# Softmax sums scaled on ScalarE, a copy and a quantisation step on GpSimd, and new orders in a cross-attention and FFN kernel

## The chip, the cores and the metric

One core of a Trainium2 chip runs the whole program. The metric is the device time of one execution in microseconds (us). ScalarE is ACT in the profile, VectorE is DVE, GpSimd is POOL, TensorE is PE and the queue of SyncE, which issues all transfers, is SPq.

## The reference

For each of 32 batches of 256 rows by 256 features, the reference computes

```python
x = x + attention(layernorm(x), keys=side, grid=ctx, mask)    # 16 heads of 64
x = x + ffn_fp8(layernorm(x))                                 # 256 -> 256
```

The attention has 256 keys from `side`, which the mask can shut out, and 256 grid keys from `ctx`, which it can't. Queries, keys and values are projections with biases, in float32. `att = softmax(q k^T / 8)` runs over all 512 keys, the output of the 16 heads goes through `Wo` and a bias. The FFN scales its bf16 input, rounds it to float8 e4m3fn, multiplies it by a weight rounded the same way, and adds a bias.

## The kernel before

**Tiling.** The batch is the outer loop: batch 0 and batch 31 are written out, the 30 between run in a loop of each engine. Within a batch there are 16 heads; each head has two query tiles t of 128 rows, so 32 tiles (h, t) of 128x512 scores. Heads go in pairs (2p, 2p+1). Float32 matmuls are made of three products of rounded high and low parts. Projections come in chunks of four heads (`CHUNKS`, L70), each into one of six PSUM banks (`BANK`, L90); each score tile has a bank too (`SCORE_BANK`, L96).

**One tile.** TensorE writes the scores (L970). VectorE's `mins` (L1585) applies the mask and takes the row's extreme into `neg_max`. ScalarE's `exps` (L1168) takes the exponential in place with the row sum in `sums`. For each pair of tiles VectorE's `sscale` (L1594) multiplies two sums by 2^-14, and `recip` (L1600) inverts them. ScalarE's `his16` (L1178) writes the normalised probabilities as float16, VectorE's `los16` (L1607) writes what the rounding left out. SyncE's `turns` (L468) transposes both halves by DMA. The turned tile is widened to float32 by `convs`: tile t = 0 by ScalarE (L1194), tile t = 1 by GpSimd (L697). TensorE's `outputs` (L986) multiplies by the values; ScalarE's `o_los` (L1186) and VectorE's `o_adds` (L1619) add the two halves into `o_t`. Head 0 goes to `o_first` first, since the `Wo` product of the batch before still reads `o_t`; VectorE's `first_head` (L1624) copies it over later.

**Beside the tiles.** GpSimd splits keys and values into high and low parts (L683, L689), adds a bias to x (`copy_x`, L667), scales the FFN's input and finishes the output. `quantise` (L1465 to L1475) rounds to float8 in six steps of 128x512 on VectorE. `copy_keys` (L1153) and `split_his` (L1139) are ScalarE's, `copy_values` (L1515), `split_los` (L1488), `attended` (L1528) and the normalisations VectorE's.

**What sets the order.** Every engine executes a list written out by hand, in order: SyncE from L560, GpSimd from L781, TensorE from L1052, ScalarE from L1334, VectorE from L1817. A semaphore wait holds all that stands behind it on its engine. SyncE's list mixes the transposing DMAs with loads that wait for a buffer: `load_mask` (L393) waits until the pair of heads four heads earlier has had its `mins`, `load_x` (L452) waits for `copy_x`. All waits through `wait_apart` show as L369. Slots are few: four turned tiles, two heads' widened tiles, four heads of sums.

```python
def turns(c, h, t):                                    # SyncE, L461
    wait_apart(sp, "sp", conv_done[t], c.head(h) - 1)  # slot of head h-2 widened
    wait_apart(sp, "sp", lo16_done, c.tile(h, t) + 1)
    sp.dma_start_transpose(pt16[...], p16[...])
def sscale(c, h, t):                                   # VectorE, L1589
    dve.wait_ge(exp_done, c.tile(h, t) + 2)
    V.tensor_scalar(both, both, 1.0 / P_SCALE, None, ALU.mult)
```

Of the kernel before, what the change touches and what calls it, by code (L numbers as in the profile page):

```python
# [30 lines left out]
ALU = mybir.AluOpType  # L31
# [15 lines left out]
TURNING = 2 * QT  # L47
SCORE_SCALE = -1.0 / DK ** 0.5
# [46 lines left out]
}  # L95
SCORE_BANK = {  # L96
# [10 lines left out]
TAIL_BANK = (5, 2)  # L107
# [6 lines left out]
def counted(chunks, kinds, bank=None):  # L114
    return sum(chunk[0] in kinds and bank in (None, BANK[chunk]) for chunk in chunks)


class Batch:
# [55 lines left out]
    def tile(self, h, t):  # L174

        return 2 * QT * self.pair(h) + 2 * t + h % 2

# [7 lines left out]
def xattn_ffn_kernel(nc, x, side_t, ctx_t, mask, wq_t, bq, wk_t, bk, wgk_t, bgk, wv_t, bv, wgv_t, bgv,  # L185
                     wo_t, bo, ffn_w, s_in, s_k, ffn_bias, out):
    with ExitStack() as ctx:
# [86 lines left out]
        conv_done = [sem("conv_done0"), sem("conv_done1")]  # L274
# [117 lines left out]
        def _(sp):  # L392
# [68 lines left out]
            def turns(c, h, t):  # L461
# [3 lines left out]
                if some(c.head(h) - 1):  # L465
                    wait_apart(sp, "sp", conv_done[t], c.head(h) - 1)
# [12 lines left out]
            load_mask(p, 8)  # L479
# [7 lines left out]
            load_mask(p, 9)  # L487
            load_const(v_bias[:, 0, :], row(bv, H * DK), v_bias_loaded)
            load_const(v_bias[:, 1, :], row(bgv, H * DK), v_bias_loaded)
            load_weight("k", 1)  # L490
            load_weight("gk", 1)
            load_weight("q", 1)
            load_weight("q", 2)
            load_weight("v", 1)
            turns(p, 16, 0)
            load_weight("gv", 1)
            turns(p, 17, 0)
# [3 lines left out]
            load_mask(f, 2)  # L501
            turns(p, 16, 1)
            weight_split("k", 1)
            weight_split("gk", 1)
            load_weight("k", 2)
            weight_split("q", 1)
            weight_split("v", 1)
            load_weight("gk", 2)
            turns(f, 1, 1)
            turns(f, 2, 0)  # L510
            turns(f, 3, 0)
# [4 lines left out]
            turns(f, 3, 1)  # L516
            load_mask(f, 3)
            weight_split("k", 2)
            load_weight("gv", 2)
            turns(f, 4, 0)  # L520
            turns(f, 5, 0)
            load_mask(f, 4)
            turns(f, 4, 1)
            load_ctx(f)
            load_x(f)
# [5 lines left out]
            load_mask(f, 5)  # L531
            turns(f, 8, 0)
            load_mask(f, 6)
            turns(f, 9, 0)
            turns(f, 8, 1)
            load_side(f)
# [4 lines left out]
            turns(f, 10, 1)  # L541
            turns(f, 11, 1)
# [5 lines left out]
            turns(f, 14, 0)  # L548
            turns(f, 15, 0)
            weight_split("gk", 2)  # L550
            weight_split("gv", 2)
            sp.dma_start(wo_sb[:], wo_t.rearrange("(t p) n -> p t n", p=P)).then_inc(wo_loaded, 16)
# [3 lines left out]
            load_mask(f, 9)  # L556
            turns(f, 17, 0)
            turns(f, 16, 1)

            def batch(c):  # L560
                turns(c, 1, 1)
                load_mask(c, 2)
                turns(c, 2, 0)
                load_mask(c, 3)
# [27 lines left out]
                turns(c, 12, 0)  # L592
                turns(c, 13, 0)
                turns(c, 12, 1)
                turns(c, 13, 1)
                load_mask(c, 8)
                turns(c, 14, 0)
                turns(c, 15, 0)
                load_mask(c, 9)
                turns(c, 14, 1)  # L600
                turns(c, 15, 1)
                store(c)
                turns(c, 16, 0)
                turns(c, 17, 0)
                turns(c, 16, 1)

# [12 lines left out]
        def _(pool):  # L619
# [71 lines left out]
            def convs(c, h, t):  # L691
                if c.has_head(h):
# [4 lines left out]
                    nc.gpsimd.tensor_scalar(dst, src, 1.0 / P_SCALE, 1.0, ALU.mult, ALU.mult).then_inc(conv_done[t], 1)  # L697
# [24 lines left out]
            kv_hi_of(p, "k1", 0)  # L722
            kv_lo_of(p, "k1", 0)
            kv_hi_of(p, "v0", 0)
            kv_hi_of(p, "v1", 0)
            kv_lo_of(p, "v0", 0)
            kv_hi_of(f, "k0", 1)
            kv_lo_of(p, "v1", 0)
            kv_lo_of(f, "k0", 1)
# [1289 lines left out]
```

## Time and profile before

| | us |
|---|---|
| median of 3 runs | 2677.5 (2676.24 to 2682.42) |
| the profiled execution's own time | 2682.32 |
| its span, first to last instruction | 2679.5 |
| mean granted TensorE clock | 0.973 |
| busy: TensorE / VectorE / ScalarE / GpSimd | 2312.0 / 2431.2 / 2375.2 / 1881.2 |

Busy time of an engine is the time in which it executed at least one instruction; groups of instructions can add up to more, since neighbours overlap. In a row of a group, "busy us, mean ns of one" is followed by the idle time of the engine just before those instructions and who ended it. A wait is named by the instruction that had to wait, then `<-`, then the one that ended the wait.

### The profile page before, as it was taken

Reading aid. Unit: us, or ns where it says so; the run is one execution under the profiler, and the core shown is the slowest. Engines: PE = TensorE matmul, PEld = TensorE weight load, DVE = VectorE, ACT = ScalarE, POOL = GpSimd, SP = SyncE. Lnnn points to the kernel's source line nnn. Section 1 sums busy time; section 2 is a strip of 40 time slices with the busy share of each in tenths; the row PEclk is TensorE's granted clock in tenths of the full one; section 3 lists DMA queues with packets and bytes.
Section 4 is the critical chain, followed back from the end, with each engine's and each line's share of the span. In section 5 each row is a group of like instructions: output and inputs, shape, how many; then the busy total and the mean of one; then the engine's idle time right before and its main releaser. Section 6 shows DMA issues by size and latency. Waiting matters only on the chain.

```text
span 2679.5 us, 65895 instructions
## 1 busy us (share of the span) xinstructions
PE 2312.0 (86%) x16128; PEld 1951.8 (73%) x16128; DVE 2431.2 (91%) x5855; ACT 2375.2 (89%) x4944; POOL 1881.2 (70%) x1987
## 2 busy tenths in 40 slices
PE   6888988888888889988889888899888888888985
PEld 5777777777777777777778767777777777777774
DVE  7889999999998999899999999999999999999995
ACT  6988999889989889898899899899988998988985
POOL 4676767777667777677776777776777766776764
PEclk8999999999999999999999999999999999999997
DMA  7766666666666666666666666666666666666664
GB/s 181 138 130 127 124 133 129 135 126 136 122 131 129 131 127 126 135 126 137 125 137 123 131 127 134 126 125 135 127 135 128 135 122 131 130 131 126 126 131 83
DMA packets 1178191, 347.94 MB, mean 130 GB/s; under 512 B 1106992, under 2 KB 1176624, under 8 KB 1178160
## 3 DMA queue, kind: packets, MB, share of 16 engines
q1 hardware_dynamic: 1178160, 347.59, 64.0%
q8 instruction: 12, 0.20, 0.0%
q14 instruction: 19, 0.16, 0.0%
HBM read 66.40 MB, written 8.39 MB: 28 GB/s over the span
## 4 chain that ended last, share of the span: by engine, by line
DVE 35%; issue 23%; ACT 19%; SPq 9%; PE 7%; DMA 5%; DVEq 1%; ACTq 1%; POOL 1%; POOLq 0%
DVE p L1607 8%; DVE ps_work L1585 6%; ACT ps_work L1168 5%; DMA pt<-p 5%; ACT p L1178 4%; SPq L468 4%; PE ps_work L856 4%; DVE sums L1594 3%; ACT pt L1194 3%; SPq L420 3%; DVE o_t L1619 3%; DVE kv_out L1515 2%; ACT kv_out L1153 2%; ACT q_hi L1139 2%; DVE q_lo L1488 2%
## 5 line engine op out<-in xcount | busy, mean ns | idle before, releaser
L1178 ACT ACTIVATE p<-ps_work,recips 128x512 f16<-128x512 f32 x1024 | 677.9, 690 | 146.7 <-DVE recips L1600 89.2
L1607 DVE SCALAR_TENSOR_TENSOR p<-ps_work,recips,p 128x512 f16<-128x512 f32 x1024 | 736.0, 742 | 65.4 <-ACT p L1178 65.1
L1168 ACT ACTIVATE ps_work<-ps_work,neg_max 128x512 f32<-128x512 f32 x1024 | 677.6, 663 | 52.2 <-DVE neg_max L1585 49.3
L697 POOL TENSOR_SCALAR pt<-pt 128x1024 fp32r<-128x1024 f16 x512 | 549.7, 1074 | 205.9 <-DMA pt<-p 171.4
L1585 DVE CUSTOM_DVE_ANT_1 ps_work<-ps_work,mask_sb 128x512 f32<-128x512 f32 x896 | 604.1, 704 | 48.5 <-PE ps_work L970 28.4
L986 PE MATMUL ps_o<-pt,v_hl 128*128 128x256 f32 x4096 | 609.7, 294 | 29.8 <-DVE o_t L1619 19.4
L986 PEld LDWEIGHTS ps_o<-pt,v_hl 128*128 128x128 f32 x4096 | 529.2, 192 | 122.4 <-issue 66.1
L1194 ACT ACTIVATE pt<-pt 128x1024 fp32r<-128x1024 f16 x512 | 541.1, 1063 | 40.2 <-DMA pt<-p 40.2
L683 POOL TENSOR_SCALAR k_hi<-kv_out 128x512 fp32r<-128x512 f32 x256 | 171.5, 670 | 326.4 <-ACT kv_out L1153 322.6
L970 PE MATMUL ps_work<-k_hi,q_hi 64*128 64x512 f32 x1024 | 257.2, 496 | 166.1 <-ACT kv_out L1153 48.5
L689 POOL TENSOR_TENSOR k_lo<-kv_out,k_hi 128x512 fp32r<-128x512 f32 x256 | 336.1, 1313 | 15.6
L689 POOL TENSOR_TENSOR v_hl<-kv_out,v_hl 128x512 fp32r<-128x512 f32 x256 | 338.0, 1326 | 10.4
L683 POOL TENSOR_SCALAR v_hl<-kv_out 128x512 fp32r<-128x512 f32 x256 | 177.3, 693 | 171.8 <-DVE kv_out L1515 169.1
L970 PEld LDWEIGHTS ps_work<-k_hi,q_hi 64*128 64x128 f32 x1024 | 99.1, 186 | 271.8 <-ACT kv_out L1153 79.3
L938 PE MATMUL ps_work<-wo_sb,o_t 128*128 128x256 f32 x992 | 229.6, 384 | 8.0 <-ACT kv_out L1153 6.1
L1619 DVE TENSOR_TENSOR o_t<-ps_o,o_lo 64x256 f32<-64x256 f32 x480 | 197.2, 411 | 35.6 <-ACT o_lo L1186 28.4
L938 PEld LDWEIGHTS ps_work<-wo_sb,o_t 128*128 128x128 f32 x992 | 183.4, 190 | 56.2 <-DVE o_first L1619 18.7
L1153 ACT ACTIVATE kv_out<-ps_work,qk_bias 128x256 f32<-128x256 f32 x512 | 215.9, 480 | 9.2 <-PE ps_work L856 7.6
L1594 DVE TENSOR_SCALAR sums<-sums 128x2 f32<-128x2 f32 x512 | 204.4, 399 | 10.2 <-ACT ps_work L1168 8.9
L1168 ACT ACTIVATION_READ_ACCUMULATOR ps_work<-ps_work,neg_max 128x1 f32 x1024 | 211.3, 206 | 0.0
L970 PE MATMUL ps_work<-k_lo,q_hi 64*128 64x512 f32 x1024 | 208.9, 399 | 0.0
L970 PE MATMUL ps_work<-k_hi,q_lo 64*128 64x512 f32 x1024 | 208.9, 400 | 0.0
(119 smaller groups left out, 5706.1 us busy)
## 6 DMA issues: line engine op xcount, KB each, us to landing
mask_sb<-mask_dram SPq DMA_DIRECT2D x256, 128.0 KB, 2.4
pt<-p SPq DMA_TRANSPOSE x1024, 3.1
x_sb<-x_dram SPq DMA_DIRECT2D x32, 256.0 KB, 2.7
side_raw<-side_t_dram SPq DMA_DIRECT2D x32, 256.0 KB, 3.5
scr_b<-ctx_t_dram SPq DMA_DIRECT2D x32, 256.0 KB, 2.9
out_dram<-y SPq DMA_DIRECT2D x31, 256.0 KB, 2.2
wo_sb<-wo_t_dram SPq DMA_DIRECT2D x1, 1024.0 KB, 6.0
z<-xq SPq DMA_TRANSPOSE x64, 2.4
```

Source lines behind the costliest of these rows:

```text
L683: nc.gpsimd.tensor_scalar(hi, src, 1.0, 0.0, ALU.mult, ALU.add).then_inc(kv_hi_part, 1)
L689: nc.gpsimd.tensor_tensor(lo, src, hi.bitcast(F32), ALU.subtract).then_inc(kv_ready, 1)
L697: nc.gpsimd.tensor_scalar(dst, src, 1.0 / P_SCALE, 1.0, ALU.mult, ALU.mult).then_inc(conv_done[t], 1)
L938: last = mm(dst, o_t[:, p, tile], wo_sb[:, p, :], start=(p == 0), stop=(p == H // 2 - 1))
L970: last = mm(ps_work[:, banks[e], :], q[own, n % 2, a, rows], k[own, n % 2, a, :], start=(i == 0), stop=(i == 2))
L986: last = mm(ps_o[:, h % 2, 0:S], v_hl[:, n % 2, kt, i, :], pt[:, h % 2, part, kt, :], start=(kt == 0 and part == 0), stop=(kt == KT - 1 an ...
L1168: nc.scalar.activation(s, s, ACT.Exp, bias=neg_max[:, h % HEADS, t:t + 1], scale=-1.0, accum_out=sums[:, h % HEADS, t:t + 1]).then_inc(exp ...
L1178: nc.scalar.activation(p16[:, slot(h, t), 0, :], ps_work[:, SCORE_BANK[h % H // 2, t, h % 2], :], ACT.Copy, scale=recips[:, h % HEADS, t:t ...
L1194: nc.scalar.activation(dst, src, ACT.Copy, scale=1.0 / P_SCALE).then_inc(conv_done[t], 1)
L1585: V.tensor_tensor_reduce(out=s, in0=s, in1=mask_sb[:, row::MASK_ROWS - row, :], scale=MASK_STEP, scalar=SCORE_LIMIT, op0=ALU.add, op1=ALU.min,
L1594: V.tensor_scalar(both, both, 1.0 / P_SCALE, None, ALU.mult).then_inc(sum_scaled, 1)
L1607: V.scalar_tensor_tensor(out=p16[:, slot(h, t), 1, :], in0=ps_work[:, SCORE_BANK[h % H // 2, t, h % 2], :], scalar=recips[:, h % HEADS, t: ...
```

## The change

- `sscale` moves from VectorE to ScalarE: 16 instructions of 128x2 in each batch, now an ACTIVATE Copy with a constant scale.
- `first_head` moves from VectorE to GpSimd, behind `convs(6, 1)`. It signals `first_moved`; the two `Wo` chunks of TensorE wait for it, and so does the next `o_adds` of a head 0.
- Step 2 of `quantise` moves from VectorE to GpSimd, behind the low part of `v1` of group 1. Steps 1 and 3 to 6 stay.
- `conv_done` is counted by engine, not by tile. `POOL_WIDENS` is empty, so each engine widens what it did.
- All five lists, the two bank tables and the order of start-up are new; some of the head 0 to 3 work moves over the loop's edge.

The core of the diff (the new orders are cut to the stretches spoken of below):

```diff
+POOL_WIDENS = ()
+def widener(h, t):
+    return "pool" if t == 1 or h % H in POOL_WIDENS else "act"
...
+            def first_head(c):                      # GpSimd
+                wait_apart(pool, "pool", o_done[0], c.pair(0) + 1)
+                if not c.first:
+                    wait_apart(pool, "pool", chunk_free[BANK["wo1_prev", 0]], c.through(("wo1_prev", 0)))
...
+                nc.gpsimd.tensor_scalar(o_t[0:DK, 0, :], o_first[:], 1.0, 0.0, ALU.mult, ALU.add).then_inc(first_moved, 1)
+            def quantise(c, i):
+                if not c.first:
+                    wait_apart(pool, "pool", quant_chain, QUANT_STEPS * c.b + i - 1)
+                    nc.gpsimd.tensor_scalar(scr_b[:], scr_b[:], E4_MIN_NORMAL, E4_MAGIC, ALU.max, ALU.mult).then_inc(quant_chain, 1)
...
+            def sscale(c, h, t):                    # ScalarE
+                if c.has_head(h):
+                    act.wait_ge(exp_done, c.tile(h, t) + 2)
+                    both = sums[:, h % HEADS:h % HEADS + 2, t]
+                    nc.scalar.activation(both, both, ACT.Copy, scale=1.0 / P_SCALE).then_inc(sum_scaled, 1)
...
-            def sscale(c, h, t):                    # VectorE
-                    V.tensor_scalar(both, both, 1.0 / P_SCALE, None, ALU.mult).then_inc(sum_scaled, 1)
...
-            def first_head(c):                      # VectorE
-                V.tensor_copy(o_t[0:DK, 0, :], o_first[:])
...
             def batch(c):                           # SyncE
+                load_mask(c, 3)
                 turns(c, 1, 1)
-                load_mask(c, 2)
                 turns(c, 2, 0)
-                load_mask(c, 3)
                 turns(c, 3, 0)
                 turns(c, 2, 1)
                 turns(c, 3, 1)
-                load_mask(c, 4)
-                load_x(c)
                 turns(c, 4, 0)
                 turns(c, 5, 0)
                 turns(c, 4, 1)
+                load_mask(c, 4)
                 turns(c, 5, 1)
+                load_mask(c, 5)
                 turns(c, 6, 0)
-                load_mask(c, 5)
+                load_x(c)
                 turns(c, 7, 0)
                 turns(c, 6, 1)
+                turns(c, 7, 1)
                 load_mask(c, 6)
-                turns(c, 7, 1)
                 turns(c, 8, 0)
                 turns(c, 9, 0)
+                load_side(c)
                 turns(c, 8, 1)
-                turn_quantised(c)
                 turns(c, 9, 1)
-                load_ctx(c)
                 load_mask(c, 7)
-                load_side(c)
                 turns(c, 10, 0)
                 turns(c, 11, 0)
                 turns(c, 10, 1)
+                turn_quantised(c)
                 turns(c, 11, 1)
+                load_ctx(c)
...
             def batch(c):                           # GpSimd
...
                 kv_lo_of(c, "v1", 1)
+                quantise(c, 2)
+                convs(c, 5, 1)
...
                 convs(c, 6, 1)
+                first_head(c)
+                convs(c, 7, 1)
...
             def batch(c):                           # ScalarE, the new list's start
+                his16(c, 0, 0)
+                exps(c, 1, 1)
+                his16(c, 1, 0)
+                sscale(c, 0, 1)
+                convs(c, -1, 0)
...
                 exps(c, 4, 1)
+                sscale(c, 4, 0)
+                exps(c, 5, 1)
                 his16(c, 4, 0)
+                sscale(c, 4, 1)
                 his16(c, 5, 0)
...
             def batch(c):                           # VectorE
...
                 los16(c, 0, 1)
                 los16(c, 1, 1)
                 o_adds(c, -2)
                 o_adds(c, -1)
                 mins(c, 2, 1)
+                recip(c, 2, 0)
                 mins(c, 3, 1)
```

## Rows read from the trace of the kernel before

**Rows 1.** Page, part 1: busy time of each engine, share of the span, instructions
```profile
PE 2312.0 (86%) x16128; PEld 1951.8 (73%) x16128; DVE 2431.2 (91%) x5855; ACT 2375.2 (89%) x4944; POOL 1881.2 (70%) x1987
```

**Rows 2.** Busy time of each engine from 100 to 2590 us (PE, PEld, DVE, ACT, POOL)
```profile
100.00:2590.00 2490.00, 2182.86 (x15291) 1843.15 (x15290) 2285.16 (x5518) 2241.83 (x4674) 1779.27 (x1876) 0.98 0.64 130
```

**Rows 3.** The chain that ended last, by line, shares of the span
```profile
DVE p L1607 8%; DVE ps_work L1585 6%; ACT ps_work L1168 5%; DMA pt<-p 5%; ACT p L1178 4%; SPq L468 4%; PE ps_work L856 4%; DVE sums L1594 3%; ACT pt L1194 3%; SPq L420 3%; DVE o_t L1619 3%; DVE kv_out L1515 2%; ACT kv_out L1153 2%; ACT q_hi L1139 2%; DVE q_lo L1488 2%
```

**Rows 4.** Waits of ScalarE: who it waited for, us in total, times, longest
```profile
ACT p L1178 <- DVE recips L1600: 89.2, 172, 1.5
ACT ps_work L1168 <- DVE neg_max L1585: 49.3, 116, 2.3
ACT p L1178 <- DMA pt<-p: 49.3, 33, 2.0
ACT pt L1194 <- DMA pt<-p: 40.2, 31, 1.9
```

**Rows 5.** VectorE's groups by line and shape: busy us, mean ns
```profile
L1594 DVE TENSOR_SCALAR sums<-sums 128x2 f32<-128x2 f32 x512 | 204.4, 399 | 10.2 <-ACT ps_work L1168 8.9
...
L1624 DVE COPY o_t<-o_first 64x256 f32<-64x256 f32 x32 | 29.4, 918 | 0.0
...
L1467 DVE TENSOR_SCALAR scr_b<-scr_b 128x512 f32<-128x512 f32 x32 | 25.5, 796 | 1.0
```

**Rows 6.** The tile sums: ns of its instructions, shortest, median, longest
```profile
L1594 DVE TENSOR_SCALAR sums<-sums x512: 147/163/1303, 23.8 to 2645.8; 128x2 f32<-128x2 f32 x171
L1600 DVE RECIPROCAL recips<-sums x512: 143/165/170, 24.0 to 2646.0; 128x2 f32<-128x2 f32 x171
```

**Rows 7.** VectorE in order of time around the first head's copy
```profile
1163.94 1.09 DVE L1624 COPY o_t<-o_first 64x256 f32<-64x256 f32 x1
1164.95 1.25 DVE L1594 TENSOR_SCALAR sums<-sums 128x2 f32<-128x2 f32 x1
1166.23 0.17 DVE L1600 RECIPROCAL recips<-sums 128x2 f32<-128x2 f32 x1
```

**Rows 8.** ScalarE in order of time, three places of one batch
```profile
1127.14 0.69 ACT L1178 ACTIVATE p<-ps_work,recips 128x512 f16<-128x512 f32 x1 [1.51 <-DMA pt<-p]
...
1149.13 0.66 ACT L1168 ACTIVATE ps_work<-ps_work,neg_max 128x512 f32<-128x512 f32 x1
1149.70 0.21 ACT L1168 ACTIVATION_READ_ACCUMULATOR ps_work<-ps_work,neg_max 128x1 f32 x1
...
1157.88 1.06 ACT L1194 ACTIVATE pt<-pt 128x1024 fp32r<-128x1024 f16 x1 [1.19 <-DMA pt<-p]
...
1166.43 1.27 ACT L1178 ACTIVATE p<-ps_work,recips 128x512 f16<-128x512 f32 x2 [1.25 <-DVE recips L1600]
```

**Rows 9.** ScalarE's copies of 512 and of 1024 columns from SBUF
```profile
L1198 ACT ACTIVATE wgv_hi<-wo_sb 128x1024 fp32r<-128x1024 f32 x1 | 1.1, 1054 | 0.0
...
L1198 ACT ACTIVATE wgv_hi<-y 128x512 fp32r<-128x512 f32 x1 | 0.6, 622 | 0.0
```

**Rows 10.** SyncE's queue: who it waited for
```profile
SPq L369 <- DVE neg_max L1585: 104.2, 31, 3.5
SPq L369 <- POOL xbo L667: 61.6, 30, 2.5
```

**Rows 11.** SyncE's queue in order of time, one batch
```profile
1122.77 0.38 SPq L408 DMA_DIRECT2D x_sb<-x_dram  x1
1123.65 9.69 SPq L468 DMA_TRANSPOSE pt<-p  x5
...
1140.75 0.34 SPq L402 DMA_DIRECT2D mask_sb<-mask_dram  x1
```

**Rows 12.** GpSimd's groups by line and shape
```profile
L683 POOL TENSOR_SCALAR v_hl<-kv_out 128x512 fp32r<-128x512 f32 x256 | 177.3, 693 | 171.8 <-DVE kv_out L1515 169.1
...
L629 POOL TENSOR_SCALAR var_eps<-mv 128x2 f32<-128x2 f32 x64 | 12.3, 192 | 14.4 <-DVE mv L1498 9.1 <-issue 0.2
```
**Rows 13.** TensorE's waits, the largest
```profile
PE ps_work L970 <- ACT kv_out L1153: 48.5, 88, 1.3
```

More of the change, by code:

```diff
@@ L176, in tile, with widened @@
         return 2 * QT * self.pair(h) + 2 * t + h % 2
+    def widened(self, engine, h, t):
+        tiles = WIDENED[engine]
+        return len(tiles) * (self.b + h // H) + sum(tile <= (h % H, t) for tile in tiles)
     def has_head(self, h):
@@ L505, in _ @@
             load_weight("k", 2)
+            load_side(f)
+            turns(p, 16, 1)
+            turns(f, 1, 1)
             weight_split("q", 1)
@@ L779, in _ @@
             kv_lo_of(f, "v1", 0)
+            convs(f, 16, 1)
             def batch(c):
@@ L981, in outputs @@
                     pe.wait_ge(o_done[h % 2], c.pair(h))
-                for t in range(QT):
-                    pe.wait_ge(conv_done[t], c.head(h) + 1)
+                for by in ("pool", "act"):
+                    if by in (widener(h, 0), widener(h, 1)):
+                        pe.wait_ge(conv_done[by], c.widened(by, h, QT - 1))
                 for kt in range(KT):
@@ L1229, in _ @@
             exps(f, 2, 1)
-            his16(f, 2, 0)
-            his16(f, 3, 0)
+            weight_hi("k", 2)
             exps(f, 3, 1)
-            convs(f, 0, 0)
+            copy_keys(f, "k1", 1)
+            sscale(f, 2, 1)
+            o_los(f, 0)
             convs(f, 1, 0)
+            exps(f, 4, 0)
             his16(f, 2, 1)
-            copy_keys(f, "k1", 1)
+            exps(f, 5, 0)
+            sscale(f, 4, 0)
             his16(f, 3, 1)
-            exps(f, 4, 0)
-            exps(f, 5, 0)
+            exps(f, 4, 1)
@@ L1277, in _ @@
+            his16(f, 8, 0)
+            his16(f, 9, 0)
+            his16(f, 8, 1)
+            o_los(f, 4)
+            o_los(f, 5)
+            split_his(f, "q", 3)
             convs(f, 7, 0)
-            o_los(f, 5)
+            his16(f, 9, 1)
             copy_keys(f, "k0", 3)
-            his16(f, 8, 1)
-            split_his(f, "q", 3)
-            his16(f, 9, 1)
+            exps(f, 10, 0)
+            exps(f, 11, 0)
+            o_los(f, 6)
+            o_los(f, 7)
+            sscale(f, 10, 0)
@@ L1297, in _ @@
-            his16(f, 11, 1)
-            o_los(f, 8)
+            sscale(f, 12, 0)
             convs(f, 10, 0)
-            split_his(f, "zt_next", 0)
             his16(f, 12, 0)
             his16(f, 13, 0)
-            o_los(f, 9)
-            convs(f, 11, 0)
             exps(f, 12, 1)
             exps(f, 13, 1)
-            split_his(f, "q", 0)
+            sscale(f, 12, 1)
+            o_los(f, 8)
+            split_his(f, "zt_next", 0)
             his16(f, 12, 1)
+            o_los(f, 9)
@@ L1320, in _ @@
+            copy_keys(f, "k0", 0)
+            o_los(f, 11)
             his16(f, 14, 1)
+            his16(f, 15, 1)
             convs(f, 13, 0)
+            copy_keys(f, "k1", 0)
             o_los(f, 12)
-            his16(f, 15, 1)
-            copy_keys(f, "k1", 0)
+            convs(f, 14, 0)
             exps(f, 16, 0)
             exps(f, 17, 0)
-            convs(f, 14, 0)
-            his16(f, 16, 0)
-            his16(f, 17, 0)
+            o_los(f, 13)
+            sscale(f, 16, 0)
@@ L1398, in batch @@
                 exps(c, 10, 1)
+                sscale(c, 10, 0)
+                exps(c, 11, 1)
                 o_los(c, 6)
-                o_los(c, 7)
                 his16(c, 10, 0)
                 his16(c, 11, 0)
-                exps(c, 11, 1)
+                copy_keys(c, "k1", 3)
+                convs(c, 8, 0)
+                sscale(c, 10, 1)
                 convs(c, 9, 0)
+                his16(c, 10, 1)
+                his16(c, 11, 1)
                 exps(c, 12, 0)
-                his16(c, 10, 1)
@@ L1428, in batch @@
-                exps(c, 14, 1)
+                o_los(c, 10)
+                sscale(c, 14, 0)
+                exps(c, 14, 1)
+                his16(c, 14, 0)
+                exps(c, 15, 1)
+                his16(c, 15, 0)
+                copy_keys(c, "k0", 0)
+                sscale(c, 14, 1)
+                o_los(c, 11)
                 split_his(c, "q", 0)
-                exps(c, 15, 1)
+                his16(c, 14, 1)
+                his16(c, 15, 1)
                 convs(c, 13, 0)
-                his16(c, 14, 1)
+                convs(c, 14, 0)
@@ L1705, in _ @@
+            mins(f, 4, 1)
+            quantise(f, 1)
+            mins(f, 5, 1)
             los16(f, 2, 1)
+            quantise(f, 2)
             los16(f, 3, 1)
             quantise(f, 3)
-            mins(f, 4, 1)
-            mins(f, 5, 1)
+            recip(f, 4, 0)
+            o_adds(f, 0)
             weight_lo("gk", 2)
-            quantise(f, 4)
-            sscale(f, 4, 0)
-            o_adds(f, 0)
-            recip(f, 4, 0)
-            sscale(f, 4, 1)
-            recip(f, 4, 1)
@@ L1826, in batch @@
+            o_adds(f, 12)
+            o_adds(f, 13)
+            recip(f, 16, 1)
+            los16(f, 17, 0)
+            mins(f, 18, 0)
+            mins(f, 19, 0)
+            def batch(c):
                 los16(c, 0, 1)
@@ L1957, in _ @@
+                mins(c, 17, 1)
+                recip(c, 16, 0)
+                copy_values(c, "v1", 0)
+                los16(c, 16, 0)
+                o_adds(c, 13)
+                los16(c, 17, 0)
+                recip(c, 16, 1)
+                mins(c, 18, 0)
+                mins(c, 19, 0)
             with dve.Fori(1, B - 1) as b:
```

723 lines of the change are left out of this document (345 added, 378 removed), and 20 rows, old and new, of tables (BANK, SCORE_BANK).

## The prediction

> **What bounds the kernel now.** I read the page's busy times first: the reader is to see that no engine is alone. VectorE is busy for 2431 us of 2679.5, ScalarE for 2375, TensorE for 2312, GpSimd for 1881 [rows 1]. The main part from 100 to 2590 us shows the same picture: ScalarE is idle for 2490 - 2241.8 = 248 us there, VectorE for 205 [rows 2]. So of ScalarE's 304 us of idle time some 56 lie at the two ends, where the pipeline fills and drains; a change of order can't remove these. The chain that ended last goes through VectorE more than through any other engine, and 3% of it (some 80 us) is the scaling of the sums alone, L1594, an instruction on two columns [rows 3].
>
> Next I read who lets ScalarE wait: VectorE's reciprocals for 89 us and its minima for 49, the transposing DMAs for 49 (before `his16`) and 40 (before `convs`) [rows 4]. The ends, TensorE and small gaps make up the rest of the 304. These four rows matter most, since after the change ScalarE is the engine with the most work.
>
> **What leaves VectorE.** The scaling takes 204 us in 512 instructions, the first head's copy 29 us in 32, step 2 of the quantisation 25.5 us in 32 [rows 5]; together 259 us. The scaling has a mean of 399 ns but a median of 163 and a longest of 1303, while the reciprocal of the same two columns never takes over 170 [rows 6]. So (399 - 163) x 512 = 121 us of it is no work: a minority of these instructions is held up, and which ones depends on what runs beside them. The first head's copy and the scaling behind it took 1.09 and 1.25 us in one place [rows 7], and ScalarE waited for 1.25 us right behind [rows 8]. With neighbours overlapping by up to 0.1 us I count 240 of the 259 us as won on VectorE, which leaves it 2431 - 240 = 2191 us, 82% of the present span.
>
> The Trainium skill (SBUF — State Buffer, "Who interferes with whom") says that a VectorE copy or tensor_scalar in a two-port mode and a GpSimd instruction lock each other out for a whole instruction. The trace agrees with its two populations of durations.
>
> **What ScalarE gets.** It has no 128x2 ACTIVATE in the trace. From copies of 1024 and 512 columns from SBUF, 1054 and 622 ns, the line goes to 622 - 432 + 2 = about 0.19 us at two columns [rows 9]. Its neighbours overlap: the accumulator's read starts at 1149.70, 0.09 before the exponential of 1149.13 ends [rows 8]. If each new instruction overlaps, it costs 0.10 us; if it doesn't, because it waits for sums of its own engine, 0.19 plus a gap of 0.03 as before the reciprocal [rows 7], 0.22. That is 51 to 113 us over 512. In the new list only one sscale in each batch stands right behind the exponential that it needs, so I take 0.15 us, 77 us, and ScalarE comes to 2375 + 77 = 2452 us. It becomes the engine with the most work, at almost what VectorE had (2431); the second is now TensorE with 2312 where it was ScalarE with 2375.
>
> The Trainium skill (ScalarE: Activation LUTs, "Rules for kernel authors") speaks against this move: multiplications belong on VectorE. The same page ("What ACT_TABLE_LOAD costs") gives 186 ns plus 0.833 a column and an overlap of 93, an estimate of 0.095 us each or 49 us, by which the sum would be 28 us lower.
>
> **What GpSimd gets.** A 128x512 pass takes 0.69 us, a 128x2 one 0.19 [rows 12]. The quantisation step costs 31 x 0.69 = 21 us; the copy of 64x256 lies between these rows, nearer 0.44, 32 x 0.44 = 14 us. GpSimd goes to 1916 us, 72% of the span, so this lies in its idle time. Behind the step wait `convs(5, 1)` and `outputs(5)`; behind the copy `convs(7, 1)`. The copy's data, head 0, has been ready for six heads, and TensorE's new waits for it come a third of a batch or more later, so these waits cost nothing. Were GpSimd's cover gone, the price would be those 35 us.
>
> **SyncE's list.** Here the change removes two blockades. `load_x` stands in front of `turns(4, 0)` and waits for GpSimd's `copy_x`, 61.6 us in 30 times; a mask load stands in front of `turns(7, 1)` and waits for minima of heads 8 and 9, most of 104 us in 31 times [rows 10]. In one batch x is loaded at 1122.77 and only then, at 1123.65, the turn goes out [rows 11]; ScalarE's `his16` at 1127.14 waited 1.51 us for just that turn [rows 8]. The mask goes out at 1140.75 [rows 11], 3.5 us after SyncE was ready. In the new list `load_x` stands behind `turns(6, 0)` and mask 6 behind `turns(7, 1)`, where what they wait for is done. The second of ScalarE's waits, `convs` at 1157.88 for 1.19 us [rows 8], is for `turns(10, 0)`, which stood behind two turns of the FFN's input and three loads; two of those loads and the FFN's turns move away from it. One new blockade appears: mask 3 is now ahead of `turns(1, 1)` and waits for the minima of head 3, which VectorE does after two more `o_adds` and two `mins`, some 2.3 us. Its tile is wanted by `outputs(1)` only after two more score tiles, so I cost it at nothing; without that cover it is 30 x 2.3 = 69 us.
>
> **The sum.** ScalarE's busy time 2452, plus idle time. Of the 304 us, the waits for VectorE (89 + 49) lose the place behind the first head's copy, 31 x 1.25 = 39; of the remaining 50 of the reciprocals I take half off (25), of the minima's 49 a third (16), because VectorE has 240 us less to do. The turns lose the 1.5 us before `his16` (30 x 1.51 = 45) and half of the 40 before `convs` (20). Against this I set 30 us, 1 us a batch, for what is late next: a new list has waits of its own. Idle: 304 - 80 - 65 + 30 = 189. The span is 2452 + 189 = 2641. The profiled execution's own time was 2.8 us over its span and 4.8 us over the median, so the forecast is 2641 + 2.8 - 4.8 = **2639 us**, 1.4% faster. The new banks I cost at nothing: the matmuls are the same, and TensorE's 2312 us lie beside ScalarE. The bounds of the unknown price on ScalarE (51 to 113) alone give 2613 to 2675.
>
> **Rivals.** *First, ScalarE is now the bound and keeps its waits (slower).* Each sum now crosses from ScalarE to VectorE and back, in order on both, where before ScalarE waited once for two quick neighbours on VectorE. If the waits for VectorE stay at 138 us, and only the turns' 65 less 30 are won, the time is 2452 + 269 - 2 = 2719. The point from which it decides is ScalarE's idle time: above 2679.5 - 2452 = 228 us the change loses. For it: ScalarE's work grows by 3% where VectorE's was only 2% above it. Against it: the new list puts other ScalarE work between nearly every sscale and its `his16`. By the skill's rule that multiplications stay on VectorE this is what should happen.
>
> *Second, the gain is given back.* VectorE's relief meets a period that TensorE and the six banks set. TensorE waits in many small pieces, the largest group 48.5 us in 88 times [rows 13], and its list and banks are all new. The 115 us of idle time that I take off come back as TensorE's, and ScalarE's 77 is paid from what VectorE gave: 2677, no change.
>
> *Third, more is won.* The scaling's share of the chain (80 us) and the copy's (28 us) come off in full, as do the blockades (65), and ScalarE's part overlaps (51), with little late next: 2679.5 - 80 - 28 - 65 + 51 + 30 - 2 = 2586.
>
> *Fourth, mask 3 holds the turn of (1, 1)* and with it `outputs(1)`, 69 us: 2639 + 69 = 2708, slower.
>
> **How the numbers follow.** Forecast 0.53; first rival 0.15; second 0.13; third 0.13; fourth 0.06. A measurement of this kernel can tell about 0.2% (5 us) from no change. Faster: 0.53 + 0.13 + 0.04 of the second = 0.70; same 0.07, mostly of the second; slower 0.15 + 0.06 + 0.02 = 0.23. The range takes in the forecast's bounds, the third rival and most of the way to the first: 2590 to 2708.
>
> **What would show it.** ScalarE busy near 2452 and sscale near 0.19 us; VectorE near 2190 with no L1594; the reciprocals' wait of 89 us at 30 or less; `his16` and `convs` waiting under 60 us together for DMA; no long SyncE waits for `xbo` or, but for mask 3, `neg_max`. It is wrong if ScalarE's idle time is over 228 us, if the waits for recips stay, or if SyncE's wait for `neg_max` is as long as before with `outputs(1)` behind it.

## The result and the profile after

The changed kernel takes 2563.2 us (median of 4 runs, 2557.0 to 2567.2) where the kernel before takes 2676.9: a ratio of 0.957, interval 0.955 to 0.960, 4.3% faster. The forecast was 2639 with a range of 2590 to 2708: the sign was right, and the gain is three times the one forecast and lies outside the range.

The page of the changed kernel, parts 1 and 4 (busy time by engine; the chain by engine), answers to [rows 1] and [rows 3]:

```profile
span 2555.2 us, 66293 instructions
...
PE 2264.4 (89%) x16128; PEld 1929.4 (76%) x16128; DVE 2233.1 (87%) x5280; ACT 2399.7 (94%) x5456; POOL 1935.6 (76%) x2050
...
PE 35%; ACT 19%; issue 15%; DVE 14%; DMA 9%; SPq 8%; ACTq 1%; DVEq 0%; POOL 0%; POOLq 0%
```

ScalarE is the busiest engine now, at 94%. It carries 24.5 us more than before, not the 77 of the forecast, and it is idle for 155.5 us where it was idle for 304 and 189 were forecast. These two differences, 52.5 and 33.5, are the whole of the 86 us between the forecast span (2641) and the measured one. The chain that ended last runs through TensorE for 35% of the span; on the page of the kernel before it is VectorE that has 35%, and TensorE 7%. The waits of ScalarE (who it waited for, us, times, longest), to be held against [rows 4]:

```profile
ACT p L1225 <- DVE recips L1674: 28.1, 54, 0.9
ACT pt L1241 <- DMA pt<-p: 17.4, 23, 1.3
ACT ps_work L1208 <- DVE neg_max L1666: 17.3, 45, 2.8
...
ACT p L1225 <- DMA pt<-p: 6.5, 5, 2.4
```

The two waits for VectorE fell from 138 us to 45, the two for the turns from 89 to 24, and everything else rose from 76 to 86. The reciprocals' waiting has not vanished, it has changed sides: VectorE now waits for the scaled sums, in the view of one line (duration in ns: shortest, median, longest) below, but VectorE has the time. This line answers to [rows 6]:

```profile
L1216 ACT ACTIVATE sums<-sums x512: 186/205/238, 25.3 to 2521.7; 128x2 f32<-128x2 f32 x171
...
  DVE recips L1674: 114.4, 161
```

No scaling takes over 238 ns on ScalarE; on VectorE the longest took 1303. The other two moved operations, in GpSimd's groups by line and shape (busy us, mean ns), beside [rows 5]:

```profile
L730 POOL TENSOR_SCALAR scr_b<-scr_b 128x512 f32<-128x512 f32 x31 | 59.7, 1925 | 2.6
...
L724 POOL TENSOR_SCALAR o_t<-o_first 64x256 f32<-64x256 f32 x32 | 12.7, 398 | 2.5
```

The copy has the price forecast (398 against 440 ns). The quantisation step has not: 1925 ns for a max and a multiply, where I had taken the 693 of [rows 12].

### The profile page after: what moved, and what is told of

Read it like the earlier page. It is cut to its first block, busy times and chain, and to the rows that moved or that the text cites. A ratio compares the mean times of both kernels' runs of the same rounds, so it can differ in the third digit from the quotient of the medians.

```text
span 2555.2 us, 66293 instructions
## 1 busy us (share of the span) xinstructions
PE 2264.4 (89%) x16128; PEld 1929.4 (76%) x16128; DVE 2233.1 (87%) x5280; ACT 2399.7 (94%) x5456; POOL 1935.6 (76%) x2050
## 4 chain that ended last, share of the span: by engine, by line
PE 35%; ACT 19%; issue 15%; DVE 14%; DMA 9%; SPq 8%; ACTq 1%; DVEq 0%; POOL 0%; POOLq 0%
PE ps_work L893 11%; PE ps_work L977 9%; PE ps_work L1009 7%; PE ps_o L1026 7%; ACT ps_work L1208 7%; DMA pt<-p 5%; SPq L483 5%; DVE p L1681 4%; ACT p L1225 4%; DVE ps_work L1666 4%; DMA x_sb<-x_dram 3%; ACT pt L1241 3%; ACT kv_out L1193 2%; SPq L434 2%; DVE kv_out L1592 1%
## 5 line engine op out<-in xcount | busy, mean ns | idle before, releaser
L1681 DVE SCALAR_TENSOR_TENSOR p<-ps_work,recips,p 128x512 f16<-128x512 f32 x1024 | 750.5, 743 | 39.6 <-ACT p L1225 37.9
L1225 ACT ACTIVATE p<-ps_work,recips 128x512 f16<-128x512 f32 x1024 | 671.5, 686 | 41.9 <-DVE recips L1674 28.1
L1208 ACT ACTIVATE ps_work<-ps_work,neg_max 128x512 f32<-128x512 f32 x1024 | 678.7, 664 | 25.9 <-DVE neg_max L1666 17.3
L1026 PE MATMUL ps_o<-pt,v_hl 128*128 128x256 f32 x4096 | 592.8, 291 | 66.9 <-ACT pt L1241 30.9
L1241 ACT ACTIVATE pt<-pt 128x1024 fp32r<-128x1024 f16 x512 | 538.3, 1061 | 25.4 <-DMA pt<-p 17.4
L705 POOL TENSOR_TENSOR v_hl<-kv_out,v_hl 128x512 fp32r<-128x512 f32 x256 | 329.7, 1288 | 15.7
L699 POOL TENSOR_SCALAR k_hi<-kv_out 128x512 fp32r<-128x512 f32 x256 | 164.5, 643 | 93.5 <-ACT kv_out L1193 88.5
L699 POOL TENSOR_SCALAR v_hl<-kv_out 128x512 fp32r<-128x512 f32 x256 | 158.9, 621 | 70.7 <-DVE kv_out L1592 55.7
L1233 ACT COPY o_lo<-ps_o 64x256 f32<-64x256 f32 x512 | 185.3, 368 | 13.7 <-PE ps_o L1026 2.8
```

Source lines behind the costliest of these rows:

```text
L699: nc.gpsimd.tensor_scalar(hi, src, 1.0, 0.0, ALU.mult, ALU.add).then_inc(kv_hi_part, 1)
L705: nc.gpsimd.tensor_tensor(lo, src, hi.bitcast(F32), ALU.subtract).then_inc(kv_ready, 1)
L1026: last = mm(ps_o[:, h % 2, 0:S], v_hl[:, n % 2, kt, i, :], pt[:, h % 2, part, kt, :], start=(kt == 0 and part == 0), stop=(kt == KT - 1 an ...
L1208: nc.scalar.activation(s, s, ACT.Exp, bias=neg_max[:, h % HEADS, t:t + 1], scale=-1.0, accum_out=sums[:, h % HEADS, t:t + 1]).then_inc(exp ...
L1225: nc.scalar.activation(p16[:, slot(h, t), 0, :], ps_work[:, SCORE_BANK[h % H // 2, t, h % 2], :], ACT.Copy, scale=recips[:, h % HEADS, t:t ...
L1241: nc.scalar.activation(dst, src, ACT.Copy, scale=1.0 / P_SCALE).then_inc(conv_done["act"], 1)
```

## The experiments

Line numbers are those of each kernel, so they shift by a few between runs. Times are medians; each ratio is to the kernel before in the same session, with its 95% interval.

### Parts in the old orders, and orders alone

**All three moves in the orders of before**, each at its place in the old lists: one scaling is shown, taken from VectorE and put behind its exponentials on ScalarE, then GpSimd's two.

```
-                sscale(c, 2, 0)
                 recip(c, 2, 0)
...
                 exps(c, 2, 1)
+                sscale(c, 2, 0)
...
+                quantise(c, 2)
                 kv_hi_of(c, "v0", 2)
...
                 convs(c, 6, 1)
+                first_head(c)
```

> The kernel before with its own orders and banks, and only the three moves: sums scaled on ScalarE (one instruction behind the exponentials where possible), head 0's copy and quantisation step 2 on GpSimd. Theory M (the moves carry the gain): 114 us less than before or nearly so, 2560 to 2600. Theory O (the new orders carry it, the moves alone find the old waits): 2640 to 2690. Of the waits: VectorE's relief should halve ScalarE's 138 us of waits for VectorE under M; under O they stay over 100.

**The orders and banks alone**, with the three moves undone (what VectorE's list gets back, of its scalings one):

```
                 los16(c, 7, 0)
+                quantise(c, 2)
+                sscale(c, 6, 1)
                 recip(c, 6, 1)
...
                 mins(c, 14, 0)
+                first_head(c)
```

> The new orders and banks with the three moves undone: sums scaled on VectorE right ahead of each reciprocal, head 0's copy and quantisation step 2 on VectorE. Theory M: about the time before, 2660 to 2700, as VectorE has its 2431 us back. Theory O: 2600 or less. If moves and orders only work together, both this and the kernel with the moves alone lie near 2677.

Measured: moves alone 2785.7 us (1.041, 1.039 to 1.043), orders alone 2783.5 (1.038, 1.034 to 1.042). Each alone loses over 100 us, and together they win 114. Neither of my theories allowed for that, and my sum had no term for it. (In the orders alone each scaling stands on VectorE right ahead of its reciprocal; no other place was tried.) The sums alone in the old orders:

> The kernel before with only the sums' scaling on ScalarE. The moves together cost 107 us; their trace shows GpSimd's quantisation step with two widenings queued behind it as the new wait. Theory Q (the quantisation step did it): this one is without it, 2600 to 2680. Theory S (the crossing of the sums between engines did it, my first rival): 2720 to 2790.

2776.9 (1.037, 1.034 to 1.040): the loss of the first run is already here. ScalarE's waits in this run show a row that neither the kernel before nor the changed one has:

```profile
ACT p L1185 <- DVE recips L1634: 88.1, 200, 1.3
ACT pt L1201 <- issue: 78.6, 29, 3.2
```

"issue" is time in which nothing that the profile records was waited for, here 2.7 us in each pass of the loop. In the old list the last instruction of a pass is a scaling that waits for ScalarE's own exponential, so I first blamed that wait. I moved it behind the jump, once with the sums and once with all three moves, and built the same place into the changed kernel:

```
             def batch(c):
+                sscale(c, 0, 1)
                 convs(c, -1, 0)
...
                 exps(c, 17, 1)
-                sscale(c, 16, 1)
```

> As the kernel before with the sums on ScalarE, but the last scaling of a batch moved over the edge of ScalarE's loop: it is now the first instruction of the next pass, not the last of this one, where its wait for its own engine's exponential held the jump back for 2.7 us in 29 passes. Theory E (that edge was the loss, 79 us of ScalarE's waits and 124 of VectorE's): 2640 to 2700. Theory S (the crossing itself costs): 2740 or more.

> All three moves in the old orders with the same repair at the loop's edge. Theory E: about 100 us under the 2786 of the moves with the stall at the edge, so 2670 to 2700; if the moves win in the old orders what they win in the new, 2560 to 2600.

> The changed kernel with the last exponential of a batch, exps(16,1), moved to the head of the next pass, so that the loop now ends with a scaling that waits for the exponential right before it. Theory E: the jump back stalls, about 2.7 us in 30 passes, 2620 to 2670. If the stall in the old orders had another cause: within 15 us of 2563.

Measured: 2716.3 (1.016, 1.014 to 1.017), 2735.4 (1.022, 1.020 to 1.024), and 2564.7 (0.958, 0.956 to 0.959). The changed kernel doesn't mind a self-wait at the end of its loop. So that wait alone isn't the cause, although moving it had helped by 61 and 50 us.

### ScalarE's loop jump

What the slow variants share is the jump at the end of ScalarE's loop. **The price of a scaling** was to be measured by doubling it, with a second 128x2 ACTIVATE behind each:

```
                 nc.scalar.activation(both, both, ACT.Copy, scale=1.0 / P_SCALE).then_inc(sum_scaled, 1)
+                nc.scalar.activation(spare[:], minus_half[:], ACT.Copy, scale=1.0 / P_SCALE)
```

> The changed kernel with a second 128x2 ACTIVATE of constants into a spare tile behind each scaling, 512 in all; it computes the same output. My prediction took 0.15 us for one, within 0.10 to 0.22: 77 us more, 2640. The trace of the changed kernel suggests 0.10 by its overlaps: 51 us, 2614.

2689.6 (1.005, 1.003 to 1.007): 126 us for 512 instructions that add 49 us to ScalarE's busy time, and again an "issue" row, 59.8 us in 29 times. In all the kernels so far that lose by it (this one, and the four with moves in the old orders) the time from ScalarE's COMPARE_BRANCH to its sequencer's next instruction is 2.6 to 3.1 us at the median, in all the others 0.24 to 0.26. So I left the changed kernel as it is and only moved its loop further down in ScalarE's program:

```
+            for n in range(16):
+                nc.scalar.activation(spare[:, n], minus_half[:], ACT.Copy, scale=1.0 / P_SCALE)
             with act.Fori(1, B - 1) as b:
```

> The changed kernel with 16 small ACTIVATEs (128x2, each to a slot of its own) on ScalarE just ahead of its loop, run once. Worth 16 x 0.10 = 2 us by themselves. Theory J (the jump back of ScalarE's loop takes 2.6 to 3.0 us instead of 0.25 when the loop starts further down in its program, about 266 instructions and more against 261 and less): the 30 jumps take 2.6 us or more each, and the kernel comes near 2563 + 30 x 2.4 = 2635 us (2610 to 2645). Rival K (the long jump has to do with what the loop holds, so that position alone changes nothing): jumps stay at 0.25 us and the time is 2563 to 2568.

2680.1 (1.001, 0.999 to 1.002). Sixteen instructions of 0.2 us, run once, take away the whole gain of the change, 45 us more than the long jumps alone would have cost by my expectation. The chain of this run in order of time (start us, us, what), at one jump:

```profile
447.18 0.20 ACT sums L1217
447.38 0.02 issue
447.41 0.78 ACT ps_work L1209 x2
448.18 1.81 issue
450.00 0.06 ACTq L1526
```

L1526 is the loop's line. This jump in the view of that line, and then one of the changed kernel's (duration in ns, then the start of the first and last, us):

```profile
L1526 ACTq COMPARE_BRANCH  x1: 45/45/45, 447.1 to 447.1; - x1
L1526 ACTq FUSED_REGOPS  x1: 59/59/59, 450.0 to 450.0; - x1
```

```profile
L1523 ACTq COMPARE_BRANCH  x1: 45/45/45, 504.3 to 504.3; - x1
L1523 ACTq FUSED_REGOPS  x1: 59/59/59, 504.5 to 504.5; - x1
```

From 447.1 to 450.0 the sequencer gets no instruction; work queued ahead covers the first microsecond, and then ScalarE stands. What it waits for is on the page, part 3, in the queue that carries instructions (packets, MB): the padded kernel and the changed one:

```profile
q14 instruction: 164, 1.34, 0.2%
```

```profile
q14 instruction: 19, 0.16, 0.0%
```

That is 145 packets of 8 KB more, 5 for each of 29 jumps: code is loaded again at each pass. In the changed kernel this queue moves nothing between 193 and 2453 us, while all jumps of the loop lie between 194 and 2452; in the padded one it moves packets in every pass, two of them at 448.5 and 450.6 us, around the jump shown. All kernels with the slow jump have 164 or 165 packets, all others 19 or 20.

The Trainium skill (Runtime: NRT & Kernel Launch, "Instruction fetch mechanics") says that most engines hold two blocks of code of 256 instructions each and that a taken branch to a target outside them must fetch it first. The packets and the 2.9 us agree with it.

The 62.7 us of "issue" in the padded kernel are little over half of its loss. TensorE shows what follows. Stretches around the jump at 447.1 of the padded kernel, and around the one at 504.3 of the changed kernel (from and to, length; busy us and instructions of PE, PEld, DVE, ACT, POOL; granted clock; DMA share; GB/s):

```profile
440.00:447.00 7.00, 7.00 (x56) 6.05 (x56) 6.90 (x16) 6.89 (x15) 6.59 (x8) 1.00 0.61 86
448.70:451.70 3.00, 0.00 (x0) 0.00 (x0) 0.77 (x2) 1.52 (x4) 2.06 (x2) 0.84 0.47 87
451.70:457.00 5.30, 5.11 (x22) 4.37 (x23) 4.22 (x10) 4.37 (x10) 1.93 (x3) 0.50 0.66 148
```

```profile
505.80:507.00 1.20, 0.03 (x2) 0.04 (x2) 0.99 (x2) 1.20 (x4) 1.04 (x1) 1.00 0.53 100
507.00:512.00 5.00, 5.00 (x40) 4.33 (x40) 4.43 (x11) 4.95 (x12) 2.96 (x3) 1.00 0.73 163
```

Behind each jump that leads back into the padded kernel's loop TensorE stands for 2.9 to 3.6 us, and behind 27 of the jumps its granted clock then falls to half, the 1.2 GHz level, for some 3 to 7 us. In the changed kernel it stands there for 0.8 to 1.2 us, and no such fall follows a jump. Over the whole run the clock is 0.950 against 0.981, and TensorE is busy for 2328.5 us against 2264.4 with the same instructions.

Three more kernels were to keep the jump at 0.25 us: the sums, and all three moves, in the old orders with the scaling ahead of the loop left on VectorE, so that nothing is added there; and the second scaling in the loop alone. ScalarE's list ahead of the loop, then VectorE's, one scaling of each:

```
             exps(f, 3, 0)
-            sscale(f, 2, 0)
...
+            sscale(f, 2, 0)
             recip(f, 2, 0)
```

> The orders of before with the scaling on ScalarE in the loop and the last batch only; in the first batch, ahead of the loop, it stays on VectorE, so the loop starts where it does in the kernel before. Theory J: jumps at 0.25 us, and the time is that of the run with its last scaling off the edge, 2716, less some 80 us: 2620 to 2650, faster than before. Rival (the crossing costs in the old orders, because the sums then wait for ScalarE's place in line): 2690 to 2780 with jumps at 0.25 us.

> The same with all three moves (scaling, first head's copy, one quantisation step) in the orders of before, the scaling of the first batch left on VectorE. Theory J: 2735 less some 80 = 2650 to 2665 (the slow quantisation step on GpSimd with the widenings behind it still costs TensorE some 20 us here). Rival: 2720 to 2785.

> The changed kernel with a second ACTIVATE of 128x2 behind each scaling inside the loop alone (480 more), the loop's start left where it is. If the 126 us of the doubled run were its price, it comes near 2563 + 118 = 2681. Theory J: the jump is at 0.25 us and 480 more cost 0.10 each, 48 us, at most 0.2 each, 96: 2611 (2590 to 2640).

Measured: 2678.0 (0.9995, 0.998 to 1.001) and 2683.4 (1.002, 1.001 to 1.003), both with a jump of 0.26 us; and 2687.8 (1.003, 1.002 to 1.005) with a jump of 3.07. All three missed their expectations. The first two have the jump expected and are still at least 18 and 28 us slower than the theory of the jump had them (the moves, the sums): with the moves in the old orders nothing is left to win. The last one was the useful one: its loop starts where the changed kernel's does and only ends later. Counted in the traces, ScalarE's jump is the recorded instruction number 534 to 568 in every kernel with the fast jump up to here, and 573 to 600 in every one with the slow jump. Either anything past some place is slow, or it matters how many blocks the loop touches. If a block holds the 256 instructions that the Trainium skill gives (Runtime: NRT & Kernel Launch, "Instruction fetch mechanics"), a boundary between 568 and 573 means one at 312 to 317 too. The changed kernel's loop begins at 261 and ends at 568, in two blocks; the padded one's, from 277 to 584, lies in three; and from 321 to 628 it would lie in two again. So more padding ought to make the kernel fast:

```
-            for n in range(16):
+            for n in range(60):
```

> The changed kernel with 60 small ACTIVATEs ahead of ScalarE's loop where the run before this had 16, which took 2680. By themselves 60 x 0.10 = 6 us. Theory P (code comes in blocks of 256 instructions and two of them are held; the loop of 307 recorded instructions jumps back at 0.25 us where it lies in two blocks, and in 2.6 to 3.1 us where it touches three): with 60 the loop starts just behind the next boundary and lies in two blocks again, so the jump is back at 0.25 us, the instruction queue moves some 20 packets instead of 164, and the time is 2563 + 6 = 2569 (2563 to 2580). Rival T (anything further down than a threshold jumps slowly): 3.0 us per jump, 164 packets, and 2680 to 2690.

> The same 60 ahead of the loop, and in the loop the second 128x2 ACTIVATE behind each scaling (480 more), which took 2688 where the loop touched three blocks. Theory P: the loop of 323 lies in two blocks, the jump takes 0.25 us, and what is left is the clean price of a small ScalarE instruction in this kernel: 480 x 0.10 = 48 us over the run with 60 alone, 2617 (2590 to 2640; 96 us over it at 0.20 each, 2665). Rival T: 2690 to 2700.

Measured: 2569.7 (0.962, 0.959 to 0.965) with 60 and 2585.9 (0.968, 0.966 to 0.970) with 60 and the second scaling in the loop. The jump is at 0.24 us and the queue moves 20 packets in both. The rival of a threshold is out, and the account by blocks foretold both jumps: the jump is dear where ScalarE's loop touches three code blocks. From these runs alone, the fast loop from 321 and the slow one from 277, a block would hold between 247 and 296 recorded instructions (an estimate), and 256 lies within that. One thing isn't separated: every slow jump (573 to 600) also lies close behind the boundary, while the two fast ones beyond it (628 and 643) lie well behind.

The pair also gives the price of a scaling without that effect. ScalarE's groups in the last run (busy us, mean ns):

```profile
L1218 ACT ACTIVATE sums<-sums 128x2 f32<-128x2 f32 x512 | 106.4, 208 | 1.3
L1220 ACT ACTIVATE spare<-minus_half 128x2 f32<-128x2 f32 x480 | 97.2, 203 | 0.0
```

480 more instructions add 41 us to ScalarE's busy time (2406.2 to 2447.6, 0.09 each, as more than half of each 0.20 overlaps) and 16.2 us to the kernel, 0.03 each, less than any of my bounds.

### What the moves are worth without the jump

The sums back on VectorE in the changed kernel, and the copy and the quantisation step back on VectorE (jump 0.26 and 0.25 us):

```
                 o_los(c, 10)
-                sscale(c, 14, 0)
...
+                sscale(c, 14, 0)
                 recip(c, 14, 0)
```

> The changed kernel with only the sums' scaling back on VectorE, right ahead of each reciprocal. If the scaling is the part that the new orders rest on, 2700 to 2780 (undoing all three moves gave 2783.5). If the three moves count by VectorE's busy time, 204 of 259 us: 2563 + 0.8 x 220 = 2739. If the scaling matters little: under 2620.

```
-                quantise(c, 2)
                 convs(c, 5, 1)
...
                 los16(c, 7, 0)
+                quantise(c, 2)
```

> The changed kernel with head 0's copy and quantisation step 2 back on VectorE, the sums staying on ScalarE. By VectorE's time (55 us of 259, each held up by GpSimd): 2563 to 2620. If GpSimd's slow step (1.92 us, where I had priced 0.69) costs more than it wins, this is faster than 2563.

Measured: 2685.5 (1.004, 1.002 to 1.006) and 2561.4 (0.958, 0.956 to 0.961). The kernels with the fast jump give this table (us):

| | no move | copy and step on GpSimd | sums on ScalarE | all three |
|---|---|---|---|---|
| orders of before | 2677 | not run | 2678 | 2683 |
| new orders | 2784 | 2685 | 2561 | 2563 |

In the new orders the sums are worth 122 us, or 222 where VectorE also keeps the copy and the step; in the old orders nothing. The waits of ScalarE tell why. Sums back, new orders:

```profile
ACT p L1218 <- DVE recips L1641: 138.4, 254, 1.7
ACT ps_work L1208 <- DVE neg_max L1626: 41.6, 69, 2.8
```

Sums on ScalarE, old orders, jump fast:

```profile
ACT p L1185 <- DVE recips L1623: 75.0, 185, 1.3
ACT pt L1201 <- DMA pt<-p: 51.5, 31, 2.0
ACT ps_work L1168 <- DVE neg_max L1608: 37.6, 90, 2.1
```

```profile
ACT 37%; issue 24%; DVE 18%; SPq 8%; PE 6%; DMA 5%; ACTq 1%; DVEq 1%; POOL 0%; POOLq 0%
```

The first kernel is VectorE's (busy 2444 of 2684 us, 36% of its chain). The second has VectorE at 2246, and its chain runs through ScalarE at 37%: each sum now crosses from ScalarE to VectorE and back with little between, and what VectorE gave is paid in ScalarE's 2414 us of work and in waits. Between this kernel and the changed one (whose two further moves are worth nothing, 2561 and 2563) the three waits fall by 75.0 - 28.1, 51.5 - 17.4 and 37.6 - 17.3, together 101 us, and busy time by 14: that is the 117 us between their spans (2672.1 and 2555.2) but for 2. So the new order needs a relieved VectorE, and the relieved VectorE needs the new order. That the crossings are what the old order pays for is read from these waits; no run puts other work between them in the old lists. Which lines of the new lists do it wasn't taken apart either.

TensorE's clock goes along with this. Its mean granted clock is 0.973 in the kernel before, 0.923 with the orders alone, 0.954 with the sums back and 0.981 in the changed kernel; its busy time is 2312, 2383, 2321 and 2264 us for the same matmuls. In the orders alone 33% of the chain is TensorE's. So a part of the 107 us that they cost, and of what the sums win back, may be a slower TensorE; no run separates it.

### SyncE's list

The two swaps in the old list; both undone in the new one; and mask 3 put back behind the turn of (1, 1):

```
                 load_mask(c, 4)
-                load_x(c)
                 turns(c, 4, 0)
+                load_x(c)
...
-                load_mask(c, 6)
                 turns(c, 7, 1)
+                load_mask(c, 6)
```

> The kernel before with two swaps in SyncE's list of a batch: turns(4,0) goes ahead of load_x, turns(7,1) ahead of mask 6. My prediction priced the first blockade at 45 us (30 waits of 1.51 us of ScalarE) and no direct gain for the second: 2632. Rival: ScalarE meets VectorE a little later instead, under 15 us gained, 2662 or more.

> The changed kernel with the two blockades put back into SyncE's list: load_x ahead of turns(4,0), mask 6 ahead of turns(7,1). If SyncE's list carries 45 to 65 us of the gain, 2608 to 2628. If the new lists leave enough time between a turn and its widening, within 10 us of 2563.

```
-                load_mask(c, 3)
                 turns(c, 1, 1)
+                load_mask(c, 3)
```

> The changed kernel with mask 3 behind turns(1,1) again, as in the kernel before. My fourth rival priced this blockade at up to 69 us: 2494 to 2563. My forecast priced it at nothing: within 5 us of 2563.

Measured: 2677.9 (0.999, 0.998 to 1.000), 2595.9 (0.969, 0.967 to 0.971) and 2565.9 (0.960, 0.957 to 0.962). The blockades cost nothing in the old orders and 33 us in the new. With them back, ScalarE's and SyncE's waits read:

```profile
ACT pt L1241 <- DMA pt<-p: 81.2, 56, 2.8
...
ACT p L1225 <- DMA pt<-p: 14.0, 32, 2.6
```

```profile
SPq L383 <- POOL xbo L683: 72.8, 30, 2.5
```

ScalarE waits 95 us for turns instead of 24, and the kernel loses 33, not 71. One reason is that while it waits for a turn, the reciprocals get ready: its wait for them is 2.3 us where it was 28.1. In the old orders the same trade takes everything: with the two swaps the wait for turns before `his16` falls from 49.3 us [rows 4] to 1.0, and the wait for the reciprocals rises from 89.2 to 134.1.

## Why the prediction was wrong

Two terms of the sum failed, ScalarE's price for the scalings (77 us where 24.5 came) and its idle time (33.5 us too little taken off), and one was left out: orders and banks were put at nothing by themselves. The steps one by one:

**What leaves VectorE: right in kind, too much of it.** No scaling takes over 238 ns now. But VectorE came to 2233, not 2191: its remaining operations took back some 60 us of the 259, so a part of the hold-up passed to them. The products `p` went from 736 to 750.5 us, and step 1 of the quantisation from 1049 to 1299 ns on average; these are 22 of the 60, and the rest I haven't placed.

**What ScalarE gets: mis-sized, and the largest miss.** The step priced a scaling at 0.15 us, 77 in all. ScalarE's busy time rose by 24.5, and one more scaling costs 0.09 us of busy time and 0.03 of the kernel's. The overlap that I had read in [rows 8] holds for nearly all of them, since the list puts other work in between. Even the lower bound (51) was 26 us too high: of these, 6 are ScalarE's products `p` (677.9 to 671.5 us) and 3 its conversions `pt` (541.1 to 538.3); the rest I can't place. The estimate of 49 us by the Trainium skill (ScalarE: Activation LUTs, "What ACT_TABLE_LOAD costs") was nearer than mine. The rule of the Trainium skill that multiplications stay on VectorE (ScalarE: Activation LUTs, "Rules for kernel authors") pointed the wrong way here: with the sums back on VectorE the changed kernel loses 122 us.

**What GpSimd gets: a wrong price, and nothing followed.** The step takes 1.92 us where I had 0.69, 60 us where I had 21; the nearest row had the same shape but not the same two operations. It lies in GpSimd's idle time: without both moves the time is 2561, the same.

**SyncE's list: right in the waits, wrong in their worth.** I took 65 us off the turns, and 65 went (89 to 24). The runs showed them to be worth 33 us in the new orders and nothing in the old ones, as waits are not summed in the time. Mask 3 was rightly costed at nothing, and the fourth rival is out.

**The idle time: too little taken off.** For VectorE's waits I took off 80 of 138 us, and 93 went; for what is late next I added 30, and 10 came. This and the price of a scaling are the 86 us. The third rival, 2586 at a chance of 0.13, came nearest, and two of its terms held: ScalarE's part overlaps, and little is late next. Two did not: it took 28 us off for the copy, which is worth nothing (2561 without it), and 65 for the blockades, which are worth 33.

**What the sum left out.** I costed orders and banks at nothing apart from these waits. They cost 107 us by themselves and are the reason why the sums gain anything. The argument of the sum, a relieved VectorE shortens ScalarE's waits, would have forecast a gain in the old orders too, and there is none (2678 and 2683); that the sign came out right is in part luck. The first rival's waits (each sum crosses and is waited for) are those of the old orders. And one risk was in no rival: 28 more recorded instructions up to ScalarE's jump brought it from number 540 to 568, within five of the first place at which a jump was slow (573); the same kernel with its jump 16 further on took 2680 us.

## What to carry to other kernels

Before you add instructions to an engine's loop, or ahead of it, compare the time from COMPARE_BRANCH to the next sequencer instruction and the packets of the instruction queue in the two profiles; where they jump (0.25 to 3 us, 19 to 164 packets), every other experiment is read through that effect, and here padding the loop to behind the next boundary gave it back. Look at TensorE's granted clock as well: in the padded kernel ScalarE's stops, 63 us in all, cost 117. Work moved off a held-up engine can pay in one order and not in another, so try the pair and not the parts; that it takes other work between the two crossings fits these runs but wasn't tested. Take a wait's sum as a bound of what its removal can bring, not as the gain.

## What the runs showed of the hardware

- ScalarE's loop of 307 recorded instructions jumps back in 0.24 to 0.26 us or in 3.07 us (medians), by its place alone. The same kernel took 2563, 2680 and 2570 us with 0, 16 and 60 small instructions ahead of the loop. Only 63 us of the 117 are "issue" on ScalarE (29 times 2.2 us). The rest comes as longer waits behind it (for minima 17 to 36 us, for `ps_o` before `o_lo` 3 to 24), with TensorE at half its clock behind 27 of the jumps and busy for 64 us more.
- Where a self-waiting instruction stood last before the slow jump, the two cost 99 us (2777 against 2678), and 38 (2716) with that instruction behind the jump: what is queued ahead of the jump hides part of it. In the first TensorE stands for 2.7 us or more behind each jump back, and its clock falls behind 23 of them; in the second it stands for 1.0 to 1.5 us, no fall follows, and the loss is what the "issue" row says, 37.5 us.
- GpSimd's max and multiply on 128x512 floats takes 1923 to 1931 ns each time, three times its other TENSOR_SCALAR passes over 128x512 floats (618 to 643 ns, L671 and L699), with no spread, which speaks against a hold-up by a neighbour. The same step took 428 to 822 ns on VectorE.
